# Values four tiles behind the scores, a fourth slot of transposed probabilities, and other rows for the first batch of layer 2

**Trace summary.** How to read it: one execution, slowest core, us unless ns; L and a number is a source line. 1 busy time by engine, 2 the same in 40 slices (tenths; PEclk the granted TensorE clock), 3 DMA queues, 4 the chain that set the end, 5 groups by cost and what they waited for, 6 DMA issues and landing times.

```text
span 282.6 us, 7110 instructions; the slowest of 8 cores (277.8 to 282.6 us)
## 1 busy us (share of the span) xinstructions
PE 252.1 (89%) x2838; PEld 197.1 (70%) x2838; DVE 219.7 (78%) x423; ACT 184.4 (65%) x329; POOL 120.4 (43%) x151
## 2 busy tenths in 40 slices
PE   7695999999997699997889999998998797999994
PEld 7473577677875577755666776685766576999883
DVE  3776999979798657988585776977699975459994
ACT  1547677887865567676576687656566768337583
POOL 5514042100557433649833545825953520024543
PEclk9779599999999899999999999999799999999998
DMA  7999669999999995699999999899999998300000
GB/s 170 307 318 202 127 127 178 107 193 164 184 201 198 176 214 109 120 260 146 248 222 223 209 213 183 142 246 134 223 175 253 170 181 163 35 2 2 3 3 15
DMA packets 139514, 46.23 MB, mean 164 GB/s; under 512 B 134886, under 2 KB 135386, under 8 KB 139354
## 3 DMA queue, kind: packets, MB, share of 16 engines
q1 hardware_dynamic: 135594, 38.96, 77.4%
q10 hardware_dynamic: 3888, 6.82, 11.6%
HBM read 12.08 MB, written 0.10 MB: 43 GB/s over the span
## 4 chain that ended last, share of the span: by engine, by line
PE 39%; DVE 21%; DMA 17%; issue 9%; ACT 7%; SPq 2%; POOL 2%; POOLq 0%; ACTq 0%; DVEq 0%
DMA pt_first<-Plo 10%; DVE Plo L1049 8%; PE banks L646 6%; PE banks L624 5%; PE banks L647 4%; PE banks L648 4%; DMA wraw<-Plo 4%; PE banks L550 4%; PE banks L626 4%; PE banks L625 4%; PE banks L590 3%; DVE mx L1074 3%; DMA first_raw<-in_ctx_main 3%; PE banks L581 2%; DVE first_raw L1119 2%
## 5 line engine op out<-in xcount | busy, mean ns | idle before, releaser
L840 ACT ACTIVATE prob<-banks,negm 128x772 f32<-128x772 f32 (+3 forms) x54 | 63.0, 1169 | 22.0 <-DVE negm L1076 12.6
L1049 DVE SCALAR_TENSOR_TENSOR Plo<-prob,rinv,Phi 128x1444 f16<-128x1444 f32 (+3 forms) x40 | 76.2, 1906 | 0.6 <-DMA wraw<-Plo 0.6
L824 ACT ACTIVATE Phi<-prob,rinv 128x1444 f16<-128x1444 f32 (+3 forms) x40 | 61.1, 1527 | 20.8 <-DVE rinv L1062 17.8
L646 PE MATMUL banks<-pt_first,Xhi 128*128 128x128 f16 (+3 forms) x334 | 57.1, 218 | 7.0 <-DMA pt_first<-Plo 7.0
L1076 DVE TENSOR_REDUCE negm<-banks 128x1 f32<-128x1444 f32 (+1 forms) x26 | 43.1, 1658 | 23.4 <-PE banks L626 23.3
L648 PE MATMUL banks<-pt_first,Xlo 128*128 128x128 f16 (+3 forms) x334 | 56.9, 217 | 0.0
L647 PE MATMUL banks<-pt_first,Xhi 128*128 128x128 f16 (+3 forms) x334 | 56.8, 217 | 0.0
L624 PE MATMUL banks<-XThi,QThi 128*128 128x512 f16 (+4 forms) x134 | 48.6, 363 | 3.2 <-ACT prob L840 3.2
L625 PE MATMUL banks<-XTlo,QThi 128*128 128x512 f16 (+4 forms) x134 | 47.8, 357 | 0.0
L626 PE MATMUL banks<-XThi,QTlo 128*128 128x512 f16 (+4 forms) x134 | 47.6, 355 | 0.0
L646 PEld LDWEIGHTS banks<-pt_first,Xhi 128*128 128x128 f16 (+1 forms) x334 | 32.4, 99 | 12.4 <-issue 9.2
(11 more groups left out here) (154 smaller groups left out, 553.0 us busy)
## 6 DMA issues: line engine op xcount, KB each, us to landing
wraw<-in_experts ACTq DMA_DIRECT2D x24, 256.0 KB, 3.8
wraw<-in_folds SPq DMA_DIRECT2D x1, 2048.0 KB, 16.2
wraw<-in_folds SPq DMA_DIRECT2D x2, 512.0 KB, 8.9
rest_params<-in_rest_params SPq DMA_DIRECT2D x1, 708.0 KB, 17.5
space<-in_ctx_main SPq DMA_DIRECT2D x1, 704.0 KB
first_raw<-in_ctx_main ACTq DMA_DIRECT2D x2, 256.0 KB, 5.6
pt_first<-Phi SPq DMA_TRANSPOSE x27, 4.7
pt_first<-Plo SPq DMA_TRANSPOSE x27, 4.3
```

The source lines that it names most:

```text
L646: mm(out, Xhi[:k, b, kt, :], ph, start=(kt == 0), stop=False)
L824: fn(Phi[:r, h, 0:keys], prob[:r, h, 0:keys], ACT.Copy, scale=rinv[:r, h:h + 1]).then_inc(S["hi_ready"], 1)
L840: fn(prob[:r, h, key:key + width], flat[:r, base:base + width], ACT.Exp, bias=negm[:r, h:h + 1], accum_out=lsum[:r, h, part:part + 1]).the ...
L1049: v.scalar_tensor_tensor(out=Plo[:r, h, cols], in0=prob[:r, h, cols], scalar=rinv[:r, h:h + 1], in1=Phi[:r, h, cols], op0=ALU.mult, op1=AL ...
```

**Old kernel.**

| | before |
|---|---|
| time, median of 3 runs | 283.47 us (282.86 to 283.75) |
| time of the profiled execution | 284.33 us |
| its span on the slowest core | 282.6 us (277.8 to 282.6 over the cores) |
| TensorE busy | 252.1 us (89%) |
| VectorE busy | 219.7 us (78%) |
| ScalarE busy | 184.4 us (65%) |
| GpSimd busy | 120.4 us (43%) |
| queue of the transposes, share of 16 DMA engines | 77.4% |
| chain that ended last | PE 39%, DVE 21%, DMA 17%, issue 9%, ACT 7% |

**Reference program.**

```python
x = x + tanh(g_xattn[0]) * xattn0(ctx_1024, layernorm(x))   # 8 heads, keys: norm(ctx) and norm(x), 1544
x = x + tanh(g_ffn[0])   * tanh(layernorm(x) @ W @ A1 @ A2 + bias)
x = x + tanh(g_xattn[1]) * xattn1(layernorm(x), ctx_1024)   # 16 heads, keys: ctx, 1444
x = x + tanh(g_ffn[1])   * moe(layernorm(x))                # 8 experts of 512, top 2

def attention(q, k, v):          # each head
    sim = einsum('bihd,bjhd->bhij', q, k) * SCALE
    return einsum('bhij,bjhd->bihd', softmax(sim), v)
```

**Patch.**

- Tiles 0 to 6 still have their values taken 3 steps behind the scores, tiles 7 to 39 now 4 steps behind. Step 10 thus takes no values, and there is one more step at the end; the pieces that follow the values of jobs 1 to 3 stand one step later, and some folds and queries are moved.
- A fourth slot of transposed probabilities lies in `first_raw`, the buffer of batch 0's raw rows. From tile 10 on the slots go round in the order 3, 1, 2, 0.
- Job 2 (batch 0, layer 2) reads its row halves from `moved`, a part of the expert weights' space, in place of `Xhi[:, 0]` and `Xlo[:, 0]`. So its `x_split` waits for no values and stands at step 6 in place of 10. Job 3 (batch 1) now takes `Xhi[:, 0]` and `Xlo[:, 0]`: its split waits for the values of job 0 and stands at step 10 in place of 17. The weights of experts 6 and 7 are split into `moved` once job 2's values are done. The experts' activations move from `first_raw` to a part of `wraw`.
- The turns of rows of job 2 and 3, and the loads and splits of the expert weights, are placed at steps one or two later at most; the two turns of job 2 stand between the halves of tiles 9 and 11.

```diff
...
 LATC = slice(NK, NK + NQ)
-SLOTS = 3
 BANK = 512
...
 NT = len(TILES)
-STEPS = NT + 3
+LAG4 = JOBS[1].first
+RING4 = LAG4 + 3
+STEPS = NT + 4
 ROWS_OF = [min(P, job.heads * NQ - t * P) for job, t in TILES]
...
 last(9, ("fold", 7))
-for _n, _g in ((8, 15), (9, 23), (10, 25), (11, 27)):
+for _n, _g in ((8, 15), (9, 17), (10, 24), (11, 26)):
     first(_g, ("fold", _n))
-for _b, _q in ((0, (14, 16, 21)), (1, (22, 24, 26))):
-    _s = JOBS[_b].first + JOBS[_b].T + 3
+for _b, _q in ((0, (14, 16, 22)), (1, (25, 28, 30))):
+    _s = JOBS[_b].first + JOBS[_b].T + (3 if _b == 0 else 4)
     first(_s, ("O", _b), ("stats", _b, PRE_FFN), ("apply", _b, PRE_FFN))
...
         first(_g, ("Q", B + _b, _k + 1))
-_s = JOBS[2].first + JOBS[2].T + 3
+_s = JOBS[2].first + JOBS[2].T + 4
 first(_s, ("O", 2), ("stats", 0, PRE_MOE), ("apply", 0, PRE_MOE))
...
 UNITS = B * E
-TAIL = [("gu", 0), ("down", 0), ("step", NT), ("gu", 1), ("down", 1), ("step", NT + 1), ("gu", 2), ("down", 2), ("step", NT + 2),
+TAIL = [("gu", 0), ("down", 0), ("step", NT), ("step", NT + 1), ("gu", 1), ("down", 1), ("step", NT + 2), ("gu", 2), ("down", 2), ("step", NT + 3),
         ("gu", 3), ("O", 3), ("stats", 1, PRE_MOE), ("down", 3), ("apply", 1, PRE_MOE), ("gu", 4), ("T", 1, PRE_MOE),
...
     POOL_WORK[_g] += [("ctx_norm", _k)]
-for _j, _g in ((2, 10), (3, 17)):
+for _j, _g in ((2, 6), (3, 10)):
     POOL_WORK[_g] += [("x_split", _j, 0), ("x_split", _j, 1)]
     POOL_WORK[_g + 1] += [("x_split", _j, 2)]
-for _n, _g in enumerate([g for g in range(12, NT) if g not in (17, 18)][:WPIECES]):
+for _n, _g in enumerate([g for g in range(12, NT) if g not in (18, 19, 31)][:WPIECES]):
     POOL_WORK[_g].append(("w_split", _n))
...
 SP_MID[9] += [("turn_rows", 2, 0)]
-SP_WORK[10] += [("turn_rows", 2, 1)]
-SP_MID[17] += [("turn_rows", 3, 0)]
-SP_MID[19] += [("turn_rows", 3, 1)]
+SP_MID[11] += [("turn_rows", 2, 1)]
+SP_MID[18] += [("turn_rows", 3, 0)]
+SP_MID[20] += [("turn_rows", 3, 1)]
 ACT_WORK = [[] for _ in range(NT)]
-for _n, _g in enumerate([g for g in range(12, NT) if g not in (17, 18)][:WPIECES]):
+for _n, _g in enumerate([g for g in range(12, NT) if g not in (18, 19, 31)][:WPIECES]):
     ACT_WORK[_g - 2].append(("weights", _n))
...
 PART = [2 * n if n < JOBS[B].first else n + JOBS[B].first for n in range(NT)]
+
+
+def lag_of(n):
+
+    return 3 if n < LAG4 else 4
+
+
+VALUES = [[n for n in range(NT) if n + lag_of(n) == g] for g in range(STEPS)]
+SLOT = [n % 3 if n < RING4 else (3, 1, 2, 0)[(n - RING4) % 4] for n in range(NT)]
+USES = [SLOT[:n + 1].count(SLOT[n]) for n in range(NT)]
+FORMER = [max([m for m in range(n) if SLOT[m] == SLOT[n]], default=None) for n in range(NT)]
...
         space = sb("space", [P, 4 * E * 3 * FF // 4])
-        first_raw = sb("first_raw", [P, 4 * FT * NQ])
+        first_raw = sb("first_raw", [P, KW])
         CW = KT * C
...
         Xlo = sb("Xlo", [P, B, KT + 1, C], F16)
+        moved = space[:, (E - 2) * 3 * FF // 2:E * 3 * FF // 2].bitcast(F16).rearrange("p (h t c) -> p h t c", h=2, c=C)
+        rows_hi, rows_lo = ([w[:, 0, :, :], w[:, 1, :, :], moved[:, k, :, :], w[:, 0, :, :]] for k, w in enumerate((Xhi, Xlo)))
         XThi = sb("XThi", [P, B, KW], F16)
...
         pt_third = wraw[:, 0:16, :].rearrange("p n c -> p (n c)").bitcast(F16)[:, 0:2 * KW].rearrange("p (h k) -> p h k", h=2)
-        PThi, PTlo = ([pt_first[:, n, w, :] for n in range(2)] + [pt_third[:, w, :]] for w in range(2))
+        pt_fourth = first_raw[:, :].bitcast(F16).rearrange("p (h k) -> p h k", h=2)
+        PThi, PTlo = ([pt_first[:, n, w, :] for n in range(2)] + [pt_third[:, w, :], pt_fourth[:, w, :]] for w in range(2))
         wstage = wraw[:, 16:32, :].rearrange("p (n f) c -> p n (f c)", n=4)
...
         ahi, alo = (w[:, 0, 0:3 * UW].rearrange("p (n w) -> p n w", n=3) for w in (QThi, QTlo))
-        sil, actf = (first_raw[:, k * 2 * UW:(k + 1) * 2 * UW].rearrange("p (n w) -> p n w", n=2) for k in range(2))
+        acts = wraw[:, 32:48, :].rearrange("p n c -> p (n c)")
+        sil, actf = (acts[:, k * 2 * UW:(k + 1) * 2 * UW].rearrange("p (n w) -> p n w", n=2) for k in range(2))
         sqs = sb("sqs", [P, 4, C], F16)
...
             lat_shift_ready xt_turned xt_hi nmr_ready xt_ready lat_split rows_turned0 rows_turned1 x_hi x_lo xt_done0 xt_done1
-            score_ready max_ready negm_ready exp_done sum_ready hi_ready lo_ready pt_hi0 pt_hi1 pt_hi2 pt_lo0 pt_lo1 pt_lo2 rinv_ready v_ready zt_done
+            score_ready max_ready negm_ready exp_done sum_ready hi_ready lo_ready pt_hi0 pt_hi1 pt_hi2 pt_hi3 pt_lo0 pt_lo1 pt_lo2 pt_lo3 rinv_ready v_ready zt_done
             ffn_tanh h_split route_ready route_exp gate_ready out_sq out_gain w_split
...
                     sp.wait_ge(S["score_ready"], PART[JOBS[b].first + JOBS[b].T])
-                rows, cols = ((Xhi, XThi), (Xlo, XTlo))[part]
+                rows, cols = ((rows_hi, XThi), (rows_lo, XTlo))[part]
                 out = cols[:, b, 0:KT * P].rearrange("p (t q) -> p t q", q=P)
-                sp.dma_start_transpose(out, rows[:, b, 0:KT, :].rearrange("p t c -> p (t c)")).then_inc(S[f"xt_done{b}"], 16)
+                sp.dma_start_transpose(out, rows[j][:, 0:KT, :].rearrange("p t c -> p (t c)")).then_inc(S[f"xt_done{b}"], 16)
...
-                h, r, kts, slot = n % 2, ROWS_OF[n], TILES[n][0].KT, n % SLOTS
-                if n >= SLOTS:
-                    sp.wait_ge(S["v_ready"], n - SLOTS + 1)
-                elif n == 2:
+                h, r, kts, slot = n % 2, ROWS_OF[n], TILES[n][0].KT, SLOT[n]
+                if FORMER[n] is not None:
+                    sp.wait_ge(S["v_ready"], FORMER[n] + 1)
+                elif slot == 2:
                     sp.wait_ge(S["piece_done"], PIECE["fold", 3] + 1)
+                elif slot == 3:
+                    sp.wait_ge(S["x_lo"], 1)
                 for part, (rows, cols, ready, name) in enumerate(((Phi, PThi, "hi_ready", "pt_hi"), (Plo, PTlo, "lo_ready", "pt_lo"))):
...
                 if k == 0:
-                    pool.wait_ge(S["v_ready"], JOBS[b].first + JOBS[b].T)
-                    g_.tensor_copy(Xhi[:, b, 0:KT, :], raw[b]).then_inc(S["x_hi"], 1)
+                    if j == 3:
+                        pool.wait_ge(S["v_ready"], JOBS[0].T)
+                    g_.tensor_copy(rows_hi[j][:, 0:KT, :], raw[b]).then_inc(S["x_hi"], 1)
                     pool.wait_ge(S["x_hi"], j - 1)
...
                 tiles = slice((k - 1) * KT // 2, k * KT // 2)
-                last = g_.tensor_tensor(Xlo[:, b, tiles, :], raw[b][:, tiles, :], Xhi[:, b, tiles, :], ALU.subtract)
+                last = g_.tensor_tensor(rows_lo[j][:, tiles, :], raw[b][:, tiles, :], rows_hi[j][:, tiles, :], ALU.subtract)
                 if k == 2:
...
                     pool.wait_ge(S["piece_ready"], PIECE["X", 1, 2] + 1)
+                if (e, k) == (E - 2, 0):
+                    pool.wait_ge(S["v_ready"], JOBS[3].first)
                 pool.wait_ge(S[f"wstage_{s}"], 16 * (n // 4 + 1))
...
                 for name in ("pt_hi", "pt_lo"):
-                    pe.wait_ge(S[f"{name}{n % SLOTS}"], 16 * (n // SLOTS + 1))
+                    pe.wait_ge(S[f"{name}{SLOT[n]}"], 16 * USES[n])
                 out = zbank[:, 0:r]
...
                     k = job.last if final else P
-                    ph, pl = (w[n % SLOTS][:k, kt * r:(kt + 1) * r] for w in (PThi, PTlo))
-                    mm(out, Xhi[:k, b, kt, :], ph, start=(kt == 0), stop=False)
-                    mm(out, Xhi[:k, b, kt, :], pl, start=False, stop=False)
-                    last = mm(out, Xlo[:k, b, kt, :], ph, start=False, stop=final)
+                    ph, pl = (w[SLOT[n]][:k, kt * r:(kt + 1) * r] for w in (PThi, PTlo))
+                    xh, xl = (w[job.index][:k, kt, :] for w in (rows_hi, rows_lo))
+                    mm(out, xh, ph, start=(kt == 0), stop=False)
+                    mm(out, xh, pl, start=False, stop=False)
+                    last = mm(out, xl, ph, start=False, stop=final)
                 last.then_inc(S["v_ready"], 1)
...
                         piece(e)
-                if 3 <= g:
-                    values(g - 3)
+                for n in VALUES[g]:
+                    values(n)
                 for e in LAST[g]:
...
                 if n >= 2:
-                    act.wait_ge(S[f"pt_hi{(n - 2) % SLOTS}"], 16 * ((n - 2) // SLOTS + 1))
+                    act.wait_ge(S[f"pt_hi{SLOT[n - 2]}"], 16 * USES[n - 2])
                     act.wait_ge(S["lo_ready"], n - 1)
...
                            accum_out=lsum[:r, h, part:part + 1]).then_inc(S["exp_done"], 1)
-                if 0 <= g - 3:
-                    turned_values(g - 3)
+                for n in VALUES[g]:
+                    turned_values(n)
                 for e in LAST[g]:
...
                 if n >= 2:
-                    dve.wait_ge(S[f"pt_lo{(n - 2) % SLOTS}"], 16 * ((n - 2) // SLOTS + 1))
+                    dve.wait_ge(S[f"pt_lo{SLOT[n - 2]}"], 16 * USES[n - 2])
```

**Predicted.** TensorE was taken to set the pace in the attention stages, with only its idle time able to shrink. 8 + 0.5 - 1 = 7.5 us, less 0.5 us for VectorE, gave 276.5 us, range 272.5 to 281.5 us.

**After the run.** The kernel now needs 0.78% less time.

The kernel took 281.30 us, the median of 14 runs, against 283.31 us of 14 runs of the kernel before on the same chips: a ratio of 0.9922, with a 95% interval of 0.9899 to 0.9945. By the ratio that is 2.2 us less, where 7 us were forecast; the ratio leaves out slow executions (the kernel before had one of 304.05 us), so it differs a little from that of the two medians. The profiled execution took 283.07 us, with a span of 281.3 us on its slowest core, core 1; the spans of its eight cores have a mean of 277.6 us, against 280.6 us before.

What follows compares the result with a forecast made beforehand.

Steps and rivals of the forecast that it cites:

- 8 us of these waits gone: Attention stages: of TensorE's 9.9 us of waits for transposes of the low halves, about 8 us were to go.
- 0.5 us of clock gained: TensorE's granted clock, which dips after such idle time (0.91 at the layer boundary), was to give 0.5 us more.
- 1 us lost to a step without values: Step 10 lacks 39 matmuls of values, 2.3 us of filling; perhaps 1 us of it idle there.
- 0.5 us to VectorE: VectorE, busy for about three quarters of these stretches, becomes the next limit; 0.5 us taken off the gain.
- The tail: The four values behind the last scores give step 10's work back where 17.06 of 20 us are busy before 240 us.
- the waits come where the queue of transposes is held up: Layer boundary: the split no longer waits for layer 1's values, so the turn of rows stops blocking the queue.
- The other side: Transposes' throughput sets the waits; one more step only moves them, empty step and longer tail cost 2 us: 285.5 us; slower 0.08.

**Why the forecast was right in direction and three times too large.**

The kernel before had TensorE wait for the transposed probabilities, and the forecast was 7 us less, by 8 us of these waits gone, 0.5 us of clock gained, 1 us lost to a step without values and 0.5 us to VectorE. The measured gain is 2.2 us, a ratio of 0.9922.

**The main cause.** The later values took away every wait for a transposed probability: 7.9 us as the mean of the cores before, none after. But the same new order made 5.6 us of new idle time, and more half clock: 2.5 us in waits for ScalarE's copy of a tile's finished sum out of the accumulating bank (to ZT), 1.6 us in waits for the normed tokens (1.4 us of them behind the step without values), 1.4 us for the rows of layer 2, whose second turn had been moved a step later in the queue, and 0.1 us in small ones. The total of TensorE's idle time over the stages from the scores of tile 4 to its last matmul fell only from 17.93 to 15.61 us, a difference of 2.32 us, which is the 2.34 us by which these stages became shorter; its busy time stayed at 220.0 us. With the lag alone, without the new rows' buffer, the ratio was 0.9894; with the buffer alone it was 1.0049. So the gain is the lag's. (Both kernels keep the fourth slot; the lag was not run without it.)

**The term that was mis-sized: what comes in place of the waits.** The forecast took 1.5 us off for everything new, 1 us for the step without values and 0.5 us for VectorE; it measured 5.6 us. These are the parts:
- The step without values: 1.4 us of idle time on every core, ahead of TensorE's transpose of the normed tokens, where values had covered the time before. The 1 us forecast was near.
- The tail, where the four values behind the last scores were to fill TensorE, was forecast to cost nothing. There the values of two tiles came to stand back to back with one accumulating bank, and the copy between them stood behind the last probabilities, a table load of 1.28 us and an activation on ScalarE: 1.75 us of idle time on every core, and a stretch of half clock on six of eight behind it. Two shorter waits of 0.6 us each for the same copy come at tiles 33 and 34. With the last values spread between the experts, on top of the rows' turn moved back, the 1.75 us were 0.58 us and all the half clock there was gone; from the start of tile 34 to the last matmul that kernel took 1.67 us less than the one with the turn alone moved back. This step was overlooked though the diff shows it.
- The turned rows of layer 2: up to 3.74 us on one core, 1.4 us in the mean. The diff moved that turn from ahead of tile 10's probabilities to the middle of tile 11's. Moved back, the wait is gone; but the stages from tile 4 on became only 0.55 us shorter. On two cores the transposed high half of tile 10, now behind that turn in the queue, came late (8.2 us from issue to landing on one), held up ScalarE, and with it the same scores by 3.40 and 0.69 us: 0.5 us in the mean. 0.1 us more of other waits and 0.2 us of busy time make up the rest, and for these no cause is known.

**The clock went the other way.** The forecast had the clock recover with the waits gone. In the traces the stretches of half clock come at idle times of 1.6 to 3.7 us, and the new waits are as long as the old ones. There were 11 stretches of 3.4 us on the 8 cores before and 16 after; five more at 1.7 us each, over eight cores, would be 1.1 us lost by a core in the mean, where 0.5 us had been counted as gained. In the busy time as a whole this does not show (220.0 us before and after); what offset it stays open. The price can be read from cores of the same kernel: from tile 14 to tile 24 the changed kernel takes 50.15 us on the two cores whose clock is 1.00 throughout and 51.4 to 51.7 us on the five with one stretch.

**The waits were read from the slowest core.** It had 9.9 us of waits for transposes; the cores had between 5.8 and 10.8 us, and 7.9 us in the mean. The forecast said 8 of 9.9 would go. All went, so this part of the sum came out right by luck, two errors cancelling.

**A cause that was not one.** The forecast said that the waits come where the queue of transposes is held up by the turned rows, and that the split of the context rows, no longer waiting for layer 1's values, frees the queue. With the buffer alone the values at the layer boundary (those of tile 10) still waited, 1.0 us in the mean against 1.5 us, and the sum of the waits went from 7.9 to 7.6 us. Only these 1.5 of the 7.9 us stood at the boundary; 3.7 us stood from the scores of tile 34 on, where no rows are turned. This part brought nothing that the times show.

**The other side.** It was said that the transposes' throughput might set the waits, with 285.5 us. For the waits of the values it does not: one more step of slack took them all away at the same number of packets in their queue (135,594) and a share of 78.0% in place of 77.4%. An order in the queue can still cost: of the two places tried with the lag and the new buffer for the second turn of the rows, one made waits of 1.4 us at tile 14 and the other 0.5 us.

VectorE as the next limit, for which 0.5 us were taken off, was not tested by itself.

**What to carry to other kernels.**

Before a wait is counted as gain, look for what stands next in the new order: which step has lost its filler, which two pieces now share one accumulator back to back, and what the other engine has ahead of the copy between them (a table load above all). An idle time of some 2 us can cost up to 1.7 us more by the half clock at it, as it did here in some places and cores and not in others. Read waits on all cores, since those for DMA differed by a factor of nearly two between cores of one execution. And where a change has several parts, forecast each by itself: here one part held all the gain, and the place of another in a queue cost 1.4 us of idle time.

**What the runs showed of the hardware.**

- With the change, three waits of TensorE for a result of ScalarE or VectorE agreed to 0.03 us over the 8 cores of one execution (1.75, 1.40 and 1.96 us), while in the kernel before the wait for a transposing DMA at one tile was from none to 2.84 us.
- From tile 4 to TensorE's last matmul, half clock came in stretches of the same length, 3.4 us, in all six traces, and twice of 6.8 us, at idle times of 3.74 and 3.55 us. Each began during an idle time of 1.6 to 3.7 us or at most 1.5 us behind it. At tile 12 an idle time of 1.57 us in the kernel before had none on any core, and one of 1.95 us with the change had one on three of eight. But with the change an idle time of 2.01 us at one place (the normed tokens of batch 1) was followed by it on four cores of eight, and one of the same 2.01 us at another (tile 33) on none. What decides this was not found.
